# Output projection steps moved to the start of each attention pair, and projection constants loaded in two groups

## The edit

Before, the nine projection steps of a pair were issued after groups 2 to size-2 of the pair. Now three are issued after group 0 and the other six spread over groups 1 to size-2. For a pair of 7 groups the steps by group go from 0, 0, 3, 2, 2, 2, 0 to 3, 2, 1, 1, 1, 1, 0. Pairs of block 0 have no such steps, before or after.

In the first stage, the five constants were loaded after the first four tiles of x, and TensorE and ScalarE waited for all five. Now the identity and the column constants are loaded after the first tile of x, and both engines wait for these two alone; the other three follow the fourth tile of x, and TensorE waits for them at its first use of `s_ind`.

```diff
@@ wo_steps
         i, size = n - b_first[8 * c + hp], 4 * c + 3
-        if c == 0 or not 2 <= i <= size - 2:
+        if c == 0 or i > size - 2:
             return range(0)
-        lo, hi = (-(-(j - 2) * 9 // (size - 3)) for j in (i, i + 1))
+        lo, hi = (3 + -(-(j - 1) * 6 // (size - 2)) if j else 0 for j in (i, i + 1))
         return range(9 * (8 * c + hp - 8) + lo, 9 * (8 * c + hp - 8) + hi)
@@ pe_prog
-        pe.wait_ge(k_ld, 16 * 5)
+        pe.wait_ge(k_ld, 16 * 2)
...
             pe.wait_ge(a_sq, n + 1)
+            if n == 0:
+                pe.wait_ge(k2_ld, 16 * 3)
@@ act_prog
-        a.wait_ge(k_ld, 16 * 5)
+        a.wait_ge(k_ld, 16 * 2)
@@ sp_prog
-        for t in range(4):
+        a_load_x(0)
+        for dst, src in ((s_ident, ident_in), (s_cols, cols_in)):
+            sp.dma_start(out=dst[:], in_=src).then_inc(k_ld, 16)
+        for t in range(1, 4):
             a_load_x(t)
-        for dst, src in ((s_ident, ident_in), (s_cols, cols_in), (s_ind, ind_in), (s_identf, identf_in),
-                         (s_mask, mask_in)):
-            sp.dma_start(out=dst[:], in_=src).then_inc(k_ld, 16)
+        for dst, src in ((s_ind, ind_in), (s_identf, identf_in), (s_mask, mask_in)):
+            sp.dma_start(out=dst[:], in_=src).then_inc(k2_ld, 16)
         sp.dma_start(out=s_bsrc[:], in_=brow_in).then_inc(br_src, 16)
```

More of the change, by code:

```diff
@@ L230, in build_program @@
     stW1.close()
-    k_ld = sem("k_ld"); dv = Tick(sem("dve_chain"))
+    k_ld = sem("k_ld"); k2_ld = sem("k2_ld"); dv = Tick(sem("dve_chain"))
     br_src = sem("br_src"); br_spl = sem("br_spl"); br_st = sem("br_st"); br_ld = sem("br_ld")
```

## The program it belongs to

```python
# one sequence per core: x is 2048 x 1024, 16 heads of 64, inner size 4096
def attn_ref(x):
    normed = layer_norm(x, ln1_g, ln1_b)
    q, k, v = split_heads(normed @ Wqkv + bqkv)
    q = q * cos + rotate_half(q) * sin
    k = k * cos + rotate_half(k) * sin
    scores = where(causal, -inf, q @ k.T / sqrt(64))
    x = x + softmax(scores) @ v @ Wo + bo
    h = layer_norm(x, ln2_g, ln2_b)
    return x + gelu(h @ W1 + b1) @ W2 + b2

def ffn_ref(x):          # bitlinear: activations rounded to 8 bits, weights to -1, 0, 1
    return bitlinear(silu(bitlinear(x, w_gate)) * bitlinear(x, w_up), w_down)

x = layernorm(x + attn_ref(x))
x = layernorm(x + ffn_ref(x))
```

## Where the time went without the edit

| what | value |
|---|---|
| time, median of 3 (lowest to highest) | 1844.15 us (1840.43 to 1850.4) |
| the profiled execution's own time | 1837.64 us |
| span in the trace, slowest core | 1836.1 us |
| all cores in the trace | 1812.8 to 1836.1 us |
| TensorE matmuls busy | 1674.7 us (91%) |
| ScalarE busy, whole span | 718.5 us (39%) |
| 400 to 500 us: TensorE, ScalarE busy | 88.25, 90.64 us of 100 |
| 500 to 600 us: TensorE, ScalarE busy | 83.69, 91.31 us of 100 |
| first transpose of the first stage begins | 13.44 us, last waited for: the load of the mask |
| ScalarE's copies of the first 4 transposed tiles | 14.54 to 25.98 us, 32 of them |
| granted TensorE clock, 65 to 75 us, and 75 to 85 us | 0.51, 0.98 |

### Profiler output for the unedited kernel

How to read it: one execution, slowest core, us unless ns; L and a number is a source line. 1 busy time by engine, 2 the same in 40 slices (tenths; PEclk the granted TensorE clock), 3 DMA queues, 4 the chain that set the end, 5 groups by cost and what they waited for, 6 DMA issues and landing times.

```text
span 1836.1 us, 29948 instructions; the slowest of 8 cores (1812.8 to 1836.1 us)
## 1 busy us (share of the span) xinstructions
PE 1674.7 (91%) x10156; PEld 793.6 (43%) x10156; DVE 1027.5 (56%) x1670; ACT 718.5 (39%) x956; POOL 226.0 (12%) x339
## 2 busy tenths in 40 slices
PE   4789988888888997987999999999999999999997
PEld 2344443344444443433444444444444444444443
DVE  6567744655443666757767765444444444444443
ACT  3356667788998232450220401222222222222221
POOL 2000024322121111111111210000000000000000
PEclk9899977899999998998999999999999999999999
DMA  9758686643476579886575677000000000000100
GB/s 193 184 160 248 207 196 149 165 138 116 119 169 145 154 222 314 288 275 206 177 224 183 205 237 270 7 29 29 29 29 29 29 30 29 29 29 29 41 24 35
DMA packets 82166, 246.73 MB, mean 134 GB/s; under 512 B 10713, under 2 KB 27225, under 8 KB 79074
## 3 DMA queue, kind: packets, MB, share of 16 engines
q1 hardware_dynamic: 60146, 156.72, 27.4%
q0 software_dynamic: 14384, 58.73, 12.6%
q10 hardware_dynamic: 7488, 29.36, 4.7%
HBM read 216.44 MB, written 53.50 MB: 147 GB/s over the span
## 4 chain that ended last, share of the span: by engine, by line
PE 60%; DMA 16%; DVE 14%; issue 6%; ACT 1%; SPq 1%; POOL 1%; DVEq 1%; ACTq 0%; POOLq 0%
PE p_g L706 12%; PE p_u L706 12%; PE p_d L719 12%; DMA scr_w<-c_wq 8%; PE p_mlp L673 5%; PE p_h L607 3%; PE p_ac L542 3%; PE p_st L515 3%; PE p_hj L449 3%; PE p_trd L423 2%; PE p_mi L567 2%; PE p_hj L467 2%; DMA b_qt<-scr_q 2%; DMA a_wst<-wut 2%; DMA a_xt<-x 2%
## 5 line engine op out<-in xcount | busy, mean ns | idle before, releaser
L1162 ACT ACTIVATE b_pt<-p_st,a_bneg 128x1024 bf16<-128x1024 f32 (+1 forms) x288 | 289.0, 1071 | 51.4 <-PE p_st L515 48.5
L1038 DVE SCALAR_TENSOR_TENSOR d_h<-p_u,g_dcu,d_sg 128x512 f32<-128x512 f32 x128 | 95.9, 750 | 324.7 <-PE p_u L706 323.9
L706 PE MATMUL p_g<-d_wg,d_xqt 128*128 128x512 fp8e4 x1024 | 242.7, 380 | 4.4 <-ACT d_xqt L1227 4.4
L706 PE MATMUL p_u<-d_wu,d_xqt 128*128 128x512 fp8e4 x1024 | 242.8, 380 | 0.0
L719 PE MATMUL p_d<-d_wd,d_hqt 128*128 128x512 fp8e4 x1024 | 231.1, 379 | 0.9 <-ACT d_hqt L1227 0.9
L607 PE MATMUL p_h<-c_xn2t,c_w1b 128*128 128x512 bf16 x1024 | 226.8, 381 | 5.4 <-ACT c_h1t L1194 5.4
L673 PE MATMUL p_mlp<-c_w2b,c_h1t 128*128 128x512 bf16 x1024 | 229.2, 385 | 1.1 <-ACT c_h1t L1194 1.1
L1248 ACT ACTIVATE d_sg<-p_g,g_dcg 128x512 f32<-128x512 f32 x128 | 88.0, 687 | 310.5 <-PE p_g L706 310.5
L1194 ACT ACTIVATE c_h1t<-p_h,c_cols 128x512 bf16<-128x512 f32 x128 | 86.4, 686 | 270.1 <-PE p_h L607 266.0
L673 PEld LDWEIGHTS p_mlp<-c_w2b,c_h1t 128*128 128x128 bf16 x1024 | 101.7, 99 | 127.1 <-issue 10.1
L542 PE MATMUL p_ac<-a_KV,b_pt 128*128 128x65 bf16 x2176 | 130.2, 203 | 27.8 <-DVE b_an L873 19.7
(11 more groups left out here) (141 smaller groups left out, 1683.9 us busy)
## 6 DMA issues: line engine op xcount, KB each, us to landing
a_wst<-wgt SPq DMA_DIRECT2D x32, 512.0 KB, 5.0
a_wst<-wut SPq DMA_DIRECT2D x32, 512.0 KB, 5.3
c_wst<-wgt SPq DMA_DIRECT2D x32, 512.0 KB, 6.4
c_wmc<-wdt ACTq DMA_DIRECT2D x32, 512.0 KB, 7.1
c_wst<-wut SPq DMA_DIRECT2D x32, 512.0 KB, 5.3
c_wst<-wdt SPq DMA_DIRECT2D x32, 512.0 KB, 4.4
scr_w<-c_wq POOLq DMA_DIRECT2D x96, 128.0 KB, 5.0
b_xt<-x SPq DMA_DIRECT2D x16, 512.0 KB, 4.4
```

The source lines that it names most:

```text
L706: mm = pe.matmul(p[n % 2][:], s_xqt[t % 2][:, k * 128:(k + 1) * 128], w8[:, k * INNER + oc * 512:k * INNER + (oc + 1) * 512], start=(k == ...
L1038: v.scalar_tensor_tensor(h[:, oc * 512:(oc + 1) * 512], p_u[n % 2][:], s_dcu[:, t:t + 1], s_sg[n % 2][:], ALU.mult, ALU.mult).then_inc(d_h, 1)
L1162: a.activation(s_pt[n % 4][:].rearrange("p (s q) -> p s q", s=2)[:, :, lo:512], p_st[n % 2][:].rearrange("p (s q) -> p s q", s=2)[:, :, lo ...
```

## Timing with the edit

The edit saved 1.1% of the run time.

The changed kernel took 1825.24 us (median of 6 runs, 1817.02 to 1828.91). Its ratio to the kernel before is 0.9886, with a 95% interval of 0.9859 to 0.9913, which is about 21 us.

A forecast was written before the change was run, and what follows sets the result against it. It took the attention to hang on TensorE and ScalarE by turns. Of at most 10.5 us of filled waits it counted half, 5 us, and nothing for the constants: 1839 us, between 1830 and 1848 us.

The forecast's parts named there:

- Where the change acts: Attention, start of a pair: three steps, 0.9 us, move ahead of TensorE's wait for VectorE; the gain reaches the end.
- The bound of the sum: Attention, turns of pairs: at most TensorE's wait is filled, 24 pairs x 0.44 us = 10.5 us; half counted, 5 us.
- The relief of later groups: Attention, later groups of a pair: they lose three steps, where TensorE also carries transposes and is late for ScalarE.
- The constants worth nothing: First stage: transposes and ScalarE's copies can begin some 2 us before 13.44 us; nothing counted, TensorE only waits longer.
- the 1 us that was allowed: First stage: the second tile of x, issued behind two small loads, may cost up to 1 us on VectorE's side.
- The reason given: First stage: the chain runs through the bias rows' store, holding up SyncE's queue, then loads of x until 65 us.
- The way to the other side: Attention, pair starts: p_mi emptied late stops TensorE 0.4 us in each of 24 pairs, 1854 us; slower by over 0.5%: 0.08.

## Review

### Why the prediction was wrong

**Main cause.** The kernel got 21 us faster because TensorE's clock stays up in the attention. Where one pair of heads hands over to the next (the turn of a pair), TensorE's matmuls had thinned out: in one turn of block 2 it was busy for 2.36 of 3.70 us. Behind about half of these turns (93 falls of the clock in 192 pairs, all cores together) the granted clock fell to 1.2 GHz, and TensorE then fed ScalarE too slowly. With three steps of the output projection in the first group of a pair, the time at half clock in blocks 1 to 3 of the attention fell from 56.0 to 14.7 us (mean of the cores), and ScalarE's idle time in it from 26.7 to 7.0 us; these blocks took 307.7 us before and 287.9 us after, 19.8 us less. The cause was shown by issuing the three steps twice, once more in the first group, with nothing taken from later groups: TensorE did 72 matmuls more, the time at half clock fell to 8.1 us, and the ratio was still 0.9889. Three steps added in the middle of each pair instead left 55.5 us at half clock and gave 1.0072.

**Where the change acts: right.** The prediction put the effect in the attention, on ScalarE's wait for scores at the start of a pair, and said that it would reach the end. The blocks with steps gained 19.8 us, and the stages behind took as long as before (1233.7 and 1234.7 us).

**The bound of the sum: the step that failed.** The prediction said "At most the wait is filled: 24 pairs x 0.44 us = 10.5 us", and counted half, 5 us. The wait is TensorE's, at the turn, for VectorE to normalise the pair before. This treats each wait as worth its own length. But its larger price was what came after it, at half clock: in the turn of block 2 named above (430.2 to 433.9 us of the kernel before) ScalarE lost nothing, and it then idled for 1.80 of the next 3.40 us. The clock stood in the profile before, as 0.91, 0.93 and 0.97 in the three stretches of 100 us from 300 to 600 us, and no term was made of it.

The count in the sum was off too. The 27 waits of 0.44 us lie between 390 and 600 us, where 14 pairs begin: nearly every turn of blocks 2 and 3 has two such waits and not one. Over blocks 1 to 3 the kernel before waited 14.8 us for VectorE in this place (mean of the cores), and the changed kernel still 11.3 us. So these waits got only 3.5 us shorter, less than the 5 us that were counted, and even all of the 14.8 us would not make up the 19.8 us that these blocks gained.

Worked out afterwards: ScalarE was idle for 0.48 of the time at half clock (26.7 of 56.0 us), so 41.3 us less of it take away 19.7 us of idle time. At full clock its idle time rose by 2.4 us, which leaves 17.3 us; its exponentials were also busy for 2.4 us less, for a reason that no run shows. The Trainium skill, page "TensorE: Matmul & The Clock Gate", section "Terms", puts the price of throttled time at that time multiplied by 1 minus the clock's share. By that rule the estimate is 41.3 x 0.5 = 20.7 us, and the measured 19.8 us lie near it, in a stage that ScalarE bounds when the clock is full.

**The relief of later groups: not the main source.** The prediction had the steps help also because they leave groups in which TensorE is late. ScalarE's idle time at full clock did not fall (15.1 us before, 17.5 us after), and the steps added in the first group alone, with no group relieved, already gave 17.7 us; relieving the later groups as well, as the change does, gave 2.1 us more. Leaving out three steps of each pair, with the first group as empty as before, did shorten the blocks by 12.0 us with the clock nearly as low as before (52.7 us at half). That is the price of TensorE's work where the clock keeps falling. The two gains do not add up: 17.7 + 12.0 = 29.7 us, and the change gained 19.8 us.

**The constants worth nothing: right.** The prediction counted nothing for loading the projection constants in two groups. With that edit alone the ratio was 0.9978 (0.9942 to 1.0013). The first transposes began 1.8 us earlier, and TensorE's long pause in the first stage, which ended between 70.5 and 73.8 us by core, ended between 71.0 and 74.2 us. VectorE's statistics of the second tile of x began at 8.80 us instead of 7.76 us (mean of the cores), and at 9.00 us in the whole change, which is about the 1 us that was allowed. The reason given, that the store of the bias rows holds up the loads behind it, is not the whole: with that edit the store ended 14.5 us later, and the tile of x behind it landed only 1.5 us later (on the slowest core of each kernel).

**The way to the other side: real, but rare.** The fear was that TensorE stops at the start of a pair, 0.4 us in each of 24, because VectorE has not yet emptied `p_mi`, the PSUM tile of the projection. In blocks 1 to 3 of the changed kernel it waited for this three or four times a core, 4.2 us in the mean; the kernel before never did. Three of the waits, of 0.8 to 1.1 us, stand in blocks 1 and 2 of every core. The fourth is in block 3, on five of the eight cores, and 1.09 to 4.03 us long. In block 3 the clock fell on these five cores alone, once on each, during that wait or within 1.5 us behind it. On the slowest core it was 3.50 us, when VectorE had itself waited for a DMA. TensorE's timeline of the changed kernel has it in one line (start us, us, what, the wait ahead of it), and the stretches before and after the clock fell show its cost (stretch, length, busy us of TensorE, its weight loads, VectorE, ScalarE and GpSimd with instruction counts, granted clock, DMA share and GB/s):

```profile
553.67 0.59 PE L563 MATMUL p_mi<-a_bo,c_one 128*128 128x512 bf16 x1 [3.50 <-DVE b_x L887]
```

```profile
547.50:551.20 3.70, 2.19 (x29) 1.15 (x26) 3.24 (x6) 3.70 (x5) 1.88 (x3) 1.00 0.02 10
551.20:558.00 6.80, 3.92 (x26) 1.74 (x28) 4.08 (x13) 1.81 (x3) 1.18 (x2) 0.50 0.10 39
```

The turn was thin again (2.19 of 3.70 us), since the steps that should have filled it were behind the wait, and ScalarE worked 1.81 of the next 6.80 us. On this core these 6.8 us are all the time at half clock that block 3 still has.

### What to carry to other kernels

Where TensorE feeds another engine, read the granted clock of the stage before its waits: at full speed the wait in a turn may cost nothing, and the half speed behind it a great deal. Put independent matmuls where TensorE thins out, and take them from where it is dense; the count of matmuls matters less than where they stand (72 matmuls added at the start of the pairs made the blocks 17.7 us shorter, and 72 added in the middle made them 11.9 us longer). Then check that the filler does not depend on an engine that is late at that very place, as the wait for `p_mi` did here.

### What the runs showed of the hardware

The granted clock could fall while TensorE was still issuing matmuls, and behind short waits alone. The timeline of TensorE in the kernel before, up to the fall at 433.9 us (start us, us, what, the wait ahead of it):

```profile
431.12 0.39 PE L515 MATMUL p_st<-b_qt,a_KV 64*128 64x512 bf16 x2 [0.23 <-ACT b_pt L1162]
431.44 0.36 PE L542 MATMUL p_ac<-a_KV,b_pt 128*128 128x65 bf16 x6
432.12 0.39 PE L515 MATMUL p_st<-b_qt,a_KV 64*128 64x512 bf16 x2 [0.32 <-ACT b_pt L1162]
432.97 0.28 PE L542 MATMUL p_ac<-a_KV,b_pt 128*128 128x65 bf16 x4 [0.45 <-DVE b_an L873]
433.58 0.28 PE L542 MATMUL p_ac<-a_KV,b_pt 128*128 128x65 bf16 x4 [0.34 <-DVE b_an L873]
433.80 0.57 PE L515 MATMUL p_st<-b_qt,a_KV 64*128 64x512 bf16 x2
```

The four waits are 0.23 to 0.45 us long. The last line shows the fall: the same two matmuls now take 0.57 us instead of 0.39 us. The Trainium skill, page "TensorE: Matmul & The Clock Gate", section "What's actually happening", says that the gate follows how busy TensorE has been; the trace agrees, as the clock fell behind the thin turn of the kernel before and not behind the filled turns at the same place after.

In the profiled execution before, blocks 1 to 3 of the attention had 56.0 us at half clock of 307.7 us (mean of the cores), in many short stretches; the slowest core's mean of 0.959 over the span hides them. Block 0 of the attention, which has no projection steps to fill it, ran at half clock nearly throughout in every profiled execution (32.2 of 32.6 us before, 33.0 of 33.1 us after). Whether filler would lift it was not tried.
